# Three of the six transfers of the first chunk's keys and queries issued by GpSimd

## The diff under test

For the first group alone (first chunk, first sequence), SyncE issues the three key transfers (high, high, low), and GpSimd waits for the stored planes and issues the three query transfers (high, low, high) ahead of its weight subtractions; GpSimd itself had cleared the buffer before. GpSimd's transfers count on a semaphore of their own, `kq_first`. The first score waits for both semaphores at half the former count, and the later waits on `kq_ld[0]` are three transfers lower.

```diff
--- before.py
+++ after.py
@@ -393,6 +393,7 @@
         ordered, cleared = sem("ordered"), sem("cleared")
         plane_stored = sem("plane_stored")
         kq_ld = [sem(f"kq_ld{i}") for i in range(SEQS)]
+        kq_first = sem("kq_first")
         shifted, prob_ready, chosen_ready, counted, gates_ready = (sem(n) for n in (
             "shifted", "prob_ready", "chosen_ready", "counted", "gates_ready"))
         fourth_ready, summed_prob, inverted = sem("fourth_ready"), sem("summed_prob"), sem("inverted")
@@ -539,7 +540,9 @@
             log_rows(0, 0)
             sp.wait_ge(plane_stored, 16)
             sp.wait_ge(cleared, 1)
-            kq_load(0, 0)
+            high, low = (planes_dram[0:1, w, :, 0:SEQ].rearrange("o (q r) t -> r (o q) t", q=QUADS) for w in range(2))
+            for j, src in enumerate((high, high, low)):
+                sp.dma_start(key_query[0][:, 0, :, :].bitcast(f32)[j + 1::4, :, :], src).then_inc(kq_ld[0], 16)
             sp.wait_ge(piece_low, 2)
             log_rows(0, 1)
             run(-1, head)
@@ -600,6 +603,10 @@
                 pool.wait_ge(piece_high, i + 1)
                 nc.gpsimd.tensor_tensor(low, stage, high.bitcast(f32), ALU.subtract).then_inc(piece_low, 1)
 
+            pool.wait_ge(plane_stored, 16)
+            high, low = (planes_dram[0:1, w, :, 0:SEQ].rearrange("o (q r) t -> r (o q) t", q=QUADS) for w in range(2))
+            for j, src in enumerate((high, low, high)):
+                nc.gpsimd.dma_start(key_query[0][:, 1, :, :].bitcast(f32)[j + 1::4, :, :], src).then_inc(kq_first, 16)
             for i in range(3):
                 piece_rest(i)
             pool.wait_ge(filled, n[0])
@@ -1331,7 +1338,11 @@
                         if k == 0 and opening:
                             pe.wait_ge(values_kept, CHUNKS)
                         if k % (2 * GPS) == 0:
-                            pe.wait_ge(kq_ld[s], c * (16 * LOADS) + 16 * LOADS)
+                            if opening and s == 0:
+                                pe.wait_ge(kq_first, 16 * LOADS // 2)
+                                pe.wait_ge(kq_ld[s], 16 * LOADS // 2)
+                            else:
+                                pe.wait_ge(kq_ld[s], c * (16 * LOADS) + 16 * LOADS - (1 - s) * 16 * LOADS // 2)
                         rows = [slice(32 * (k % 2 * 2 + i), 32 * (k % 2 * 2 + i + 1)) for i in range(2)]
                         keys, queries = ([key_query[s][r, w, q, :] for r in rows] for w in range(2))
                         for i in range(2):
```

## What the kernel has to compute

```python
def _genetic_fitness(g):
    dot = jnp.einsum('bhid,bhjd->bhij', g, g)
    nrm = jnp.linalg.norm(g, axis=-1)
    corr = dot / (nrm[..., :, None] * nrm[..., None, :] + 1e-08)
    corr = corr * m                      # m: j <= i and j >= i - 128
    corr = (corr + 1.0) / 2.0
    denom = jnp.mean(corr, axis=3) + 0.5
    gene_fitness = 1.0 / (denom * jnp.sum(1.0 / denom, axis=2, keepdims=True))
    masked = corr * gene_fitness[..., None] * m + (1.0 - m) * NEG
    return jax.nn.softmax(masked, axis=-1)
...
g = x @ Wg.T + bg
v = x @ Wv.T + bv
attn = _genetic_fitness(g)
out = jnp.einsum('bhij,bhjd->bhid', attn, v)
return out @ Wo.T + bo
...
x = x + attention(layernorm(x)) + experts(layernorm(x))
```

## The kernel as it stood

| | us |
|---|---|
| median of three runs | 323.41 |
| lowest, highest | 323.37, 323.48 |
| profiled execution, its own time | 324.56 |
| profiled execution, its span | 322.8 |

### Profiler output for the unedited kernel

One profiled execution on the slowest core, in us unless ns is written; L12 is line 12 of the kernel. 1 busy time (PEld: TensorE's weight loads), 2 busy tenths in 40 slices (PEclk: granted clock), 3 DMA queues, 4 the chain that ended last, 5 costly groups with the idle time before them and its releaser, 6 DMA issues.

```text
span 322.8 us, 8243 instructions
## 1 busy us (share of the span) xinstructions
PE 282.8 (88%) x2225; PEld 202.6 (63%) x2225; DVE 271.6 (84%) x537; ACT 257.8 (80%) x603; POOL 227.5 (70%) x384
## 2 busy tenths in 40 slices
PE   0478469996998999999999989999999899999973
PEld 0377246763776676667677767676767676767742
DVE  4899998965897989788989888979888889898982
ACT  2478989998698988698689969896889698968811
POOL 5306985997488785599489749895897498967720
PEclk9999758998999999999999999999999999999996
DMA  5928413777775658737835662678467655643000
GB/s 171 386 101 210 96 28 63 212 184 189 204 188 158 165 152 221 168 121 185 220 91 147 195 189 71 162 155 226 116 145 200 151 113 148 188 118 110 30 0 32
DMA packets 31377, 48.52 MB, mean 150 GB/s; under 512 B 4080, under 2 KB 11760, under 8 KB 31344
## 3 DMA queue, kind: packets, MB, share of 16 engines
q1 hardware_dynamic: 31344, 48.14, 55.4%
HBM read 44.58 MB, written 3.54 MB: 149 GB/s over the span
## 4 chain that ended last, share of the span: by engine, by line
PE 54%; DVE 21%; ACT 8%; DMA 7%; issue 5%; SPq 2%; POOL 2%; DVEq 0%; ACTq 0%; POOLq 0%
PE H L1424 8%; PE U L1362 8%; PE H L1426 6%; PE H L1425 6%; PE S L1339 4%; PE Y L1438 4%; PE Y L1439 3%; PE Y L1440 3%; SPq L487 2%; DVE num L1152 2%; DMA key_query<-planes_dram 2%; DMA logs_dram<-plain 2%; PE TA L1376 2%; PE TB L1406 2%; DVE alpha L1129 2%
## 5 line engine op out<-in xcount | busy, mean ns | idle before, releaser
L659 POOL TENSOR_TENSOR xT<-xT,up_stage 128x512 f32<-128x512 f32 x64 | 90.3, 1412 | 26.7 <-DVE xT L1106 24.0
L648 POOL TENSOR_SCALAR_AFFINE_SELECT damp<-damp 128x256 f32<-128x256 f32 x128 | 63.6, 497 | 33.9 <-ACT damp L783 33.8
L1085 DVE SCALAR_TENSOR_TENSOR corr<-damp,S 128x384 f32<-128x384 f32 x128 | 66.9, 549 | 14.0 <-POOL damp L650 4.6
L824 ACT ACTIVATE corr<-corr 128x384 f32<-128x384 f32 x128 | 64.4, 515 | 12.0 <-DVE corr L1085 12.0
L781 ACT ACTIVATE damp<-row_log,key_log 128x256 f32<-128x256 f32 x128 | 64.3, 503 | 4.7 <-DVE corr L1085 2.2
L1074 DVE TENSOR_TENSOR hidden_lo<-xT,hidden_hi 128x512 fp32r<-128x512 f32 x68 | 63.4, 932 | 1.7 <-ACT hidden_hi L815 1.5
L1424 PE MATMUL H<-x_hi,up_hi 128*128 128x512 f32 (+1 forms) x136 | 62.7, 461 | 1.0 <-DVE xT L1106 0.9
L1106 DVE TENSOR_TENSOR xT<-xT,H 128x512 f32<-128x512 f32 x68 | 46.3, 681 | 11.0 <-PE H L1426 5.9
L1426 PE MATMUL H<-x_hi,up_lo 128*128 128x512 f32 (+1 forms) x136 | 54.8, 403 | 0.0
L1425 PE MATMUL H<-x_lo,up_hi 128*128 128x512 f32 (+1 forms) x136 | 54.6, 401 | 0.0
L783 ACT ACTIVATE damp<-row_log,key_log 128x128 f32<-128x128 f32 x128 | 50.4, 394 | 0.0
(11 more groups left out here) (185 smaller groups left out, 434.4 us busy)
## 6 DMA issues: line engine op xcount, KB each, us to landing
row_log<-logs_dram SPq DMA_DIRECT2D x32, 512.0 KB, 5.5
up_stage<-gates_dram SPq DMA_DIRECT2D x128, 128.0 KB, 4.4
key_query<-planes_dram SPq DMA_DIRECT2D x48, 128.0 KB, 3.8
planes_dram<-planes SPq DMA_DIRECT2D x4, 512.0 KB, 3.5
x<-tokens_in SPq DMA_DIRECT2D x4, 256.0 KB, 4.5
tokens_out<-x SPq DMA_DIRECT2D x4, 256.0 KB, 2.4
up_stage<-up_in SPq DMA_DIRECT2D x2, 384.0 KB, 6.8
corr<-up_in SPq DMA_DIRECT2D x2, 384.0 KB, 6.7
```

What stands on the lines that cost most here:

```text
L648: nc.gpsimd.affine_select(out=t[:, 0:3:2, :], in_=t[:, 0:3:2, :], compare_op=ALU.is_ge, fill=outside, base=0, pattern=[[0, 2], [1, P]], ch ...
L659: nc.gpsimd.tensor_tensor(hidden[hidden_slot[k]], hidden[hidden_slot[k]], gate_row[slot][:, :], ALU.mult).then_inc(gated_done.sem, 1)
L824: nc.scalar.activation(corr2[g % 2][:, h, :], corr[g % 2][:, h, :], ACT.Square, scale=0.5).then_inc(squared2.sem, 1)
L1085: nc.vector.scalar_tensor_tensor(out=corr[g % 2][:, h, :], in0=damp[k % T_RING][:, :, :].rearrange("p a b -> p (a b)"), scalar=1.0, in1=S[ ...
```

## On the chip

Change in run time: +0.88%.

| | before | changed |
|---|---|---|
| median, us | 323.41 | 326.63 |
| lowest, highest of the runs | 322.93, 323.70 | 325.88, 331.09 |
| ratio to before, 95% interval | | 1.0088 (1.0053 to 1.0122) |
| profiled execution, its own time / span | 324.56 / 322.8 | 326.63 / 324.9 |

The account below looks back on a forecast made before the run. VectorE was taken to bound the kernel where the change acts. A gain of 1.15 us times about one half, less some 0.2 us, was put at about -0.6 us: 322.8 us, between 321.6 and 324.9 us.

Parts of the forecast that it names:

- The key and query rows are off the path: First score waits for a ScalarE copy, so SyncE's saved 2 us and earlier or later rows are worth nothing.
- The price of an issue by GpSimd: GpSimd's three issues cost one to two times SyncE's 0.67 us each, 2 to 4 us from about 24.6 us.
- The feared microseconds of preparation: GpSimd's first issue might cost some microseconds of preparation, making subtractions late; part of the way to 1.5 us lost.
- What the delay does to the subtractions: Subtractions of 27.25 us start 1.5 to 3 us later; VectorE's 1.3 us stall leaves its chain or returns next operation.
- the one row seen: VectorE's 128x128 product took 1.58 us, ending with GpSimd's subtraction; its neighbour of the same shape took 0.28 us alone.
- What a missed stall is worth: VectorE escaping its stalls gains 1.15 us at best, then ScalarE limits; chance of escaping about one half.
- The sum itself: 1.15 us times about one half, less some 0.2 us for later conflicts and a second semaphore: about -0.6 us.
- The other side: Slow GpSimd issues delay subtractions, which collide with VectorE one operation further on: 1.5 us lost, 324.9 us; slower 0.27.

Follow-up runs that it names:

- a second trace of the changed kernel: The changed kernel run again without any edit, on the same chip as two other runs; 328.11 us, ratio 1.0122.
- the clearing of 1,920: The kernel before, all transfers by SyncE, with GpSimd clearing 1,920 unused columns ahead of its weight subtractions once the planes are stored; 323.89 us, ratio 0.9995.

## Afterwards

### Why the kernel became slower, and why the forecast of a small gain was wrong

**The main cause.** In the changed kernel GpSimd's first four weight subtractions start right behind its three issues and follow each other without a gap, from 26.73 to 31.38 us. A product of VectorE over 128x128, 0.28 us long when alone, begins inside the first of them and ends only with the fourth: 4.48 us, against 1.58 us before. The gates behind it come 2.27 us later (31.58 instead of 29.31 us), TensorE waits 3.60 us for them, and the delay is still 2.27 us at 53 us and 2.1 us in the span; the measured loss is 0.88% (0.53 to 1.22%), 2.8 us (1.7 to 3.9 us). In a second trace of the changed kernel the product one operation earlier was held by the same four subtractions, for 4.64 us. With a short gap put between the subtractions (0.14 us behind the first), and the three issues by GpSimd left as they are, the product took 0.60 us and the kernel was as fast as before (323.43 us, ratio 0.9993, 0.9960 to 1.0025). That is the run that shows the wait to be the cause.

**It takes both parts.** With all six transfers issued by SyncE, and GpSimd merely kept busy for as long with clearing unused columns, the same four subtractions ran without a gap from 26.59 to 31.35 us and the product got in at the end of the first: 0.80 us, 323.45 us, ratio 0.9989 (0.9950 to 1.0028). With the issues moved behind the four subtractions the loss stayed (326.62 us, ratio 1.0069, 1.0024 to 1.0114), and in its trace two other operations of VectorE took 3.67 and 4.33 us; that trace is of the longest of ten executions, 330.02 us. So a long wait was seen only where GpSimd had issued transfers at most 4.6 us before, and only where its work ran on without a gap: over the whole of all eight traces no other instruction of VectorE took more than 2.7 us. It does not come each time: with the issues as in the change and the subtractions held back until VectorE was past the product, a product over 128x384 that began 4.5 us behind the issues waited for one subtraction only (1.32 us). That kernel took 325.07 us, ratio 1.0044 (0.9997 to 1.0092), which leaves open whether part of the loss stays without the long wait at this product. What an issue changes in the way the two engines take turns is not shown by any of these traces and stays open.

**The key and query rows are off the path: right.** The forecast said that the rows, landing sooner or later by some microseconds, were worth nothing. In the changed kernel the first score again waited for a copy of ScalarE (3.16 us, at 38.80 us), with the rows long there: issued from 24.6 us on, they took at most 5.7 us to land.

**The price of an issue by GpSimd: a little under the range.** Taken as 2 to 4 us for three, it was 1.80 us (0.72 us for the first, 0.55 us for each of the others). The feared microseconds of preparation for the first one did not come: it took as long as the first of SyncE's three (0.73 us).

**What the delay does to the subtractions: wrong, and this is the step that failed.** The forecast moved the subtraction that had held the product from 27.25 us to 1.5 to 3 us later, out of its way, and allowed a stall of the old size at worst at another operation. But that subtraction moved by only 0.57 us, to 27.82 us, because GpSimd had stood idle for 0.79 us ahead of it and the delay used that up. What moved into the product's way were the two small subtractions, from 25.32 and 26.01 us to 26.73 and 27.41 us. And the size of a stall was taken from the one row seen, 1.3 us of waiting for one instruction, as if a waiting VectorE always got its turn at the next boundary; here it passed three boundaries, and 4.2 us of waiting came of it. The forecast's reading of that one row was right: the product before did end with a single subtraction.

**What a missed stall is worth: no gain seen.** The forecast gave up to 1.15 us for a VectorE that runs free. Where the product did escape, with the clearing of 1,920 or of 2,304 columns and with the gaps, the gates came 1.5 to 1.8 us earlier than before, and the ratios were 0.9995 (0.9956 to 1.0034), 0.9989 (0.9950 to 1.0028) and 0.9993 (0.9960 to 1.0025). None is apart from 1, but a gain of 1.15 us (0.9964) lies inside all three, so the term is not refuted. In the trace with gaps the first correlation began 3.4 us early (37.96 instead of 41.35 us), the fifth 0.6 us and the last 0.1 us; in the trace with 2,304 columns cleared the first and the fifth were 0.9 us early and the last 1.7 us. How much of a lead lives to the end is thus not settled.

**The sum itself.** The forecast took 1.15 us times one half, less 0.2 us, and put the result at -0.6 us. That sum gives -0.4 us, so 323.0 instead of 322.8 us. The slip is small beside the miss.

**The other side.** The strongest way to a slower kernel was named as late subtractions that collide one operation further on, 324.9 us. The collision came at the same operation, in the second trace at the one before it, and with over 4 instead of 1.5 us of waiting.

**The two engines and their turns.** The Trainium skill, in "SBUF — State Buffer", section "SBUF: two separate sides", says that VectorE with two inputs from SBUF and a GpSimd instruction that reads SBUF share one pair of ports, which the first to start holds for its whole instruction while the other is blocked. The traces agree with the block. In the kernel before, the product ended at 29.28 us, 0.15 us behind the first subtraction, which it had met:

```profile
27.25 1.88 POOL L601 TENSOR_TENSOR up_lo<-up_stage,up_hi 128x768 fp32r<-128x768 f32 x1 [0.79 <-ACT up_hi L705]
...
27.70 1.58 DVE L1004 TENSOR_TENSOR sums<-sums,per_tile 128x128 f32<-128x128 f32 x1
...
29.52 0.68 DVE L906 TENSOR_TENSOR x_lo<-U,x_hi 128x512 fp32r<-128x512 f32 x1
```

By a block of one instruction the product of the changed kernel would have taken about 0.6 us, an estimate from the first subtraction's end (27.47 us) and these 0.15 us. It took 4.48 us, and 4.64 us in the second trace, over four instructions; with the gaps it took 0.60 us. Operations of VectorE that read one input from PSUM did not wait beside the same kind of subtraction, such as x_lo<-U,x_hi at 29.52 us in the kernel before (U is in PSUM), 0.68 us long like the two of its kind behind it.

**TensorE's clock.** The mean granted clock was 0.50 from 36 to 52 us in the changed kernel and 0.57 before, and 0.67 against 1.00 from 32 to 36 us, so TensorE, which had stood still for 3.6 us, was at its lower level of 1.2 GHz (0.50) sooner. The distance between the two traces stayed at 2.27 us through this stretch, so this clock cost nothing that shows there.

### What to carry to other kernels

Before you give a half idle engine some more work, look at its gaps: the move used up a gap of 0.79 us between GpSimd's instructions. That alone cost nothing (the clearing of 2,304 columns, 0.9989), but with three transfers issued by GpSimd just ahead the row without a gap cost 2.8 us. Price such a move by the whole row of instructions that a delay pushes together under the other engine's critical operation, not by one of them. Where GpSimd must issue transfers and then run several SBUF operations in a row beside a VectorE that sets the pace, try a wait for its own last result between them: here it took back the 2.8 us at no measurable cost. No other kernel was tried.

### What was unexpected

- VectorE can be passed over at the boundary of two GpSimd instructions: through four subtractions in two traces of the changed kernel (4.48 and 4.64 us) and through one masking operation and two subtractions, beginning 4.6 us behind GpSimd's issues, with these moved later (4.33 us). In the kernels without issues by GpSimd the product or comparison began its work at the first boundary where it met these subtractions (1.58, 2.10 and 0.80 us); so did the comparison in the changed kernel itself, 15 us behind the issues (2.10 us).
- VectorE may be held beside an issue of a transfer by GpSimd too: in the run with gaps a product over 128x128 that began during the last issue took 0.55 us; in the changed kernel the same product, also begun during the last issue, took 0.28 us. With the issues moved later, a difference over 12 columns began during the first of them and ended behind the subtraction that followed them, 3.67 us in all. What decides is open.
- An issue by GpSimd took 0.55 us behind the first one, against 0.61 us by SyncE, for the same 128 KB.
